# First graph layer: layer norm folded into the transposes on TensorE, bias as a product

### What is the reference?

```python
def _layernorm(x, axis=-1, eps=1e-05):
    m = jnp.mean(x, axis=axis, keepdims=True)
    v = jnp.var(x, axis=axis, keepdims=True)
    return (x - m) / jnp.sqrt(v + eps)

def _L0_gnn_ref(hidden, mask, W_w, W_b, a_w, a_b):
    h = jnp.einsum('bnd,ed->bne', hidden, W_w) + W_b
    Dh = h.shape[-1]
    a1, a2 = (a_w[:Dh], a_w[Dh:])
    e = h @ a1
    f = h @ a2
    logits = e[:, :, None] + f[:, None, :] + a_b[0]
    u = mask * jnp.exp(logits)
    a = u / jnp.sum(u, axis=2, keepdims=True)
    h_prime = jnp.einsum('bnm,bmd->bnd', a, h)
    return h_prime

h = jnp.maximum(_layernorm(x, axis=-1), 0.0)
x = x + _L0_gnn_ref(h, adj, ...)          # layer 0, attention over the edges
h = jnp.maximum(_layernorm(x, axis=-1), 0.0)
x = x + _L1_gnn_ref(h, adj, nodemask, ...)  # layer 1, five GRU steps
...                                       # layers 2 and 3 in the same form
```

### Which lines change?

For the first layer, GpSimd builds a diagonal matrix of `rstd` for each graph, and TensorE multiplies x by it, which transposes and scales in one; a second product adds a weight matrix whose columns are all `-mean`, times the same diagonal. ScalarE applies the relu while it keeps the result, and copies the mean with its sign changed. The bias row (b0 + 0.5, with zeros in the two columns that belong to the exponents) is split into two fp32r rows in the preparation and put into the projection's PSUM region by a product with `ones2`, whose first two rows are ones. Each row of the softmax sums to one, so the bias passes through the aggregation unchanged. The last step then adds to x itself; the copy `x + b0` on GpSimd is gone, as are `nmr` on VectorE in this layer and one small copy in `finish`. The waits of the later layers count without the first layer's `ln_h`.

```diff
             def ln_pow(ph):
...
-                    back(pool, ln_h, t - 1)
+                    if ph == A_PH:
+                        back(pool, a_diag, t - 1)
+                    else:
+                        back(pool, ln_h, t - NG - 1)
+                        if t < NG + 2:
+                            pool.wait_ge(a_diag, t - 1)
...
-            def x_plus_b(g, b, _):
-
-                pool.wait_ge(w_small, 16 * len(W_SMALL))
-                pool.wait_ge(x_ld[b], (g - b) * 8 + 16)
-                back(pool, a_x1, g - 1)
-                pool.tensor_tensor(xb_s[:, b], x_all[:, g], bcast(b0row[:, :]), ALU.add).then_inc(a_xb, 1)
+            def diagonals(g, b, _):
+
+                pool.wait_ge(ln_rstd, g + 1)
+                back(pool, a_T, g - 1)
+                pool.tensor_tensor(diag_s[:, b], bcast(ident[:, :]), along(rstd[:, b]), ALU.mult).then_inc(a_diag, 1)
...
-            sweep((1, [(-1, x_plus_b), (4, ln_pow(A_PH)), (-3, deg_pow)]), (1, [(4, ln_pow(B_PH))]))
+            sweep((1, [(4, ln_pow(A_PH)), (3, diagonals), (-3, deg_pow)]), (1, [(4, ln_pow(B_PH))]))
...
-                dve.tensor_scalar(b0row[:, :], b0row[:, :], 0.5, None, ALU.add)
+                dve.tensor_scalar(b0row[:, 0:P], b0row[:, 0:P], 0.5, None, ALU.add)
+                dve.memset(b0row[:, P:P + 2], 0.0).then_inc(p_b0, 1)
+                dve.wait_ge(p_b0, 1)
+                dve.tensor_copy(b0_rows[:, :], b0row[:, :]).then_inc(p_b0, 1)
+                dve.wait_ge(p_b0, 2)
+                dve.tensor_tensor(b0row[:, :], b0row[:, :], b0_rows[:, :].bitcast(F32), ALU.subtract).then_inc(p_b0, 1)
+                dve.wait_ge(p_b0, 3)
+                dve.tensor_scalar(b0_rows[:, :], b0_rows[:, :].bitcast(F32), ident[:, 0:1], None, ALU.mult).then_inc(p_b0, 1)
+                dve.wait_ge(p_b0, 4)
+                dve.scalar_tensor_tensor(b0_rows[:, :], b0row[:, :], ident[:, 1:2], b0_rows[:, :].bitcast(F32),
+                                         ALU.mult, ALU.add).then_inc(p_b0, 1)
...
-                dve.tensor_copy(den, agg[:, :, :, P])
+                dve.tensor_tensor(den, agg[:, :, :, P], ef[:, g].rearrange("p (k j) -> p k j", j=2), ALU.mult).then_inc(a_s1, 1)
...
-                dve.wait_ge(a_s3, 2 * g + 1)
-                dve.tensor_tensor(small[:, b, 2], small[:, b, 2], ef[:, g], ALU.mult).then_inc(a_s1, 1)
...
-                dve.wait_ge(a_xb, g + 1)
...
-                                                    small[:, b, 4, j:j + 1], xb_s[:, b, j], ALU.mult, ALU.add)
+                                                    small[:, b, 4, j:j + 1], x_all[:, g, j], ALU.mult, ALU.add)
...
-                            (-2, by_pairs(finish)), (3, by_pairs(ln_shift(A_PH))), (0, take_edges), (2, prepare_more)]),
+                            (-2, by_pairs(finish)), (0, take_edges), (2, prepare_more)]),
...
+                    act.activation(flat(hT_s[:, b]), ps[:, 0], ACT.Relu).then_inc(a_hT, 1)
+                else:
+                    act.activation(hT_all[:, g], ps[:, 0], ACT.Copy).then_inc(a_hT, 1)
+
+            def minus_mean(g, b, _):
+
+                act.wait_ge(ln_mv, g + 1)
+                back(act, a_T, g - 1)
+                act.activation(nmr[:, b], mv[:, b, :, 0], ACT.Copy, scale=-1.0).then_inc(ln_nmr, 1)
...
-            sweep((1, [(2, prepare), (0, keep_adjT), (1, lambda g, b, _: keep_T(g, b, 0)), (0, exps), (3, ln_apply(A_PH, h_s, free_h))]),
+            sweep((1, [(2, prepare), (0, keep_adjT), (1, lambda g, b, _: keep_T(g, b, 0)), (0, exps), (3, minus_mean)]),
...
                 for j in range(GW):
-                    last = pe.transpose(ps[:, 0, j * P:(j + 1) * P], h_s[:, b, j], ident[:, :])
+                    o = ps[:, 0, j * P:(j + 1) * P]
+                    if layer == 1:
+                        last = pe.transpose(o, h_s[:, b, j], ident[:, :])
+                    else:
+                        pe.matmul(o, x_all[:, g, j], diag_s[:, b, j], start=True, stop=False)
+                        last = pe.matmul(o, nmr[:, b, j:j + 1].to_broadcast([P, P]), diag_s[:, b, j], start=False, stop=True)
...
-                for j in range(GW):
-                    o = (j % 2) * 256
-                    last = pe.matmul(ps[:, 2 + 4 * b + j // 2, o:o + P + 2], hT_s[:, b, j], W0e[:, :], start=True, stop=True)
+                if isinstance(g, int) and g == 0:
+                    pe.wait_ge(p_b0, 5)
+                for k in range(2):
+                    bank = ps[:, 2 + 4 * b + k].rearrange("p (j e) -> p j e", e=256)[:, :, 0:P + 2]
+                    pe.matmul(bank, ones2[:, :], bcast(b0_rows[:, :], 2), start=True, stop=False)
+                    for j in range(2):
+                        last = pe.matmul(bank[:, j], hT_s[:, b, 2 * k + j], W0e[:, :], start=False, stop=j == 1)
```

More of the change, by code:

```diff
@@ L85, in build @@
         c0 = sb("c0", [P, 2])
-        b0row = sb("b0row", [P, P])
+        b0row = sb("b0row", [P, P + 2])
+        b0_rows = sb("b0_rows", [P, P + 2], F32R)
         ab = sb("ab", [P, 1])
@@ L147, in build @@
         p_ahi = sem("prep_act_high")
-        p_ce = sem("prep_output_bias")
+        p_ce, p_b0 = sem("prep_output_bias"), sem("prep_first_bias")
         dve_met, pool_met, sp_met = sem("vector_waits_met"), sem("gpsimd_waits_met"), sem("sync_waits_met")
@@ L157, in build @@
         a_proj, a_exp, a_Y, a_agg = sem("a_projected"), sem("a_exps"), sem("a_Y"), sem("a_aggregated")
-        a_edges, a_xb, a_s1, a_s2, a_s3 = sem("a_edges"), sem("a_xb"), sem("a_den"), sem("a_rden"), sem("a_scale")
+        a_edges, a_diag, a_s1, a_s2, a_s3 = sem("a_edges"), sem("a_diagonal"), sem("a_den"), sem("a_rden"), sem("a_scale")
         a_x1 = sem("a_x1")
@@ L206, in build @@
         W_SMALL = [(r_qb, qb_in.partition_broadcast(P)), (r_kb, kb_in.partition_broadcast(P)),
-                   (ab[:, :], ab_in.partition_broadcast(P)), (b0row[:, :], b0_in.partition_broadcast(P)),
+                   (ab[:, :], ab_in.partition_broadcast(P)), (b0row[:, 0:P], b0_in.partition_broadcast(P)),
                    (b2row[:, :], b2_in.partition_broadcast(P)), (ce[:, :], fpb_in.partition_broadcast(P))]
@@ L212, in build @@
         out_dram = out.rearrange("(g j) n d -> n g j d", j=GW)
-        adj_s, h_s, hT_s, adjT_s, xb_s = work[0], work[1], work[2], work[3], work[4]
+        adj_s, h_s, hT_s, adjT_s, diag_s = work[0], work[1], work[2], work[3], work[4]
         gate_r, gate_z, pre_n, cand_n, diff, _, new_h = work
@@ L442, in stage @@
                     dve.wait_ge(ln_rstd, t + 1)
-                    back(dve, ln_h, t - 1)
+                    back(dve, ln_h, t - NG - 1)
+                    if t < NG + 2:
+                        dve.wait_ge(a_T, t - 1)
                     if gcn:
@@ L758, in keep_T @@
                     back(act, a_proj, g - 1)
-                dst = flat(hT_s[:, b]) if layer == 0 else hT_all[:, g]
-                act.activation(dst, ps[:, 0], ACT.Copy).then_inc(a_hT, 1)
+                    act.activation(flat(hT_s[:, b]), ps[:, 0], ACT.Relu).then_inc(a_hT, 1)
[5 more added lines that the diff above has]
+                act.activation(nmr[:, b], mv[:, b, :, 0], ACT.Copy, scale=-1.0).then_inc(ln_nmr, 1)
             def keep_adjT(g, b, _):
@@ L995, in transposes @@
                 t = g + NG * layer
-                pe.wait_ge(ln_h, t + 1)
+                if layer == 1:
+                    pe.wait_ge(ln_h, g + 1)
+                else:
+                    pe.wait_ge(a_diag, g + 1)
+                    pe.wait_ge(ln_nmr, g + 1)
                 back(pe, a_hT, t)
                 for j in range(GW):
-                    last = pe.transpose(ps[:, 0, j * P:(j + 1) * P], h_s[:, b, j], ident[:, :])
+                    o = ps[:, 0, j * P:(j + 1) * P]
+                    if layer == 1:
+                        last = pe.transpose(o, h_s[:, b, j], ident[:, :])
+                    else:
+                        pe.matmul(o, x_all[:, g, j], diag_s[:, b, j], start=True, stop=False)
+                        last = pe.matmul(o, nmr[:, b, j:j + 1].to_broadcast([P, P]), diag_s[:, b, j], start=False, stop=True)
                 last.then_inc(a_T, 1)
@@ L1117, in d_agg @@
                 pe.wait_ge(d_adjT, g + 1)
-                pe.wait_ge(ln_h, NG * D_PH + g + 1)
+                pe.wait_ge(ln_h, NG * (D_PH - 1) + g + 1)
                 back(pe, d_HTk, g - 1)
@@ L1186, in transpose_he @@
                 bank = 5 - g % 2
-                pe.wait_ge(ln_h, NG * E_PH + g + 1)
+                pe.wait_ge(ln_h, NG * (E_PH - 1) + g + 1)
                 back(pe, e_o, g - 2)
```

### Where does the old version spend its time?

How to read it: one execution, slowest core, us unless ns; L and a number is a source line. 1 busy time by engine, 2 the same in 40 slices (tenths; PEclk the granted TensorE clock), 3 DMA queues, 4 the chain that set the end, 5 groups by cost and what they waited for, 6 DMA issues and landing times.

```text
span 997.8 us, 18638 instructions
## 1 busy us (share of the span) xinstructions
PE 904.1 (91%) x5433; PEld 768.0 (77%) x5433; DVE 749.1 (75%) x2717; ACT 782.5 (78%) x1581; POOL 654.1 (66%) x560
## 2 busy tenths in 40 slices
PE   4777689999999999999999878499999999999997
PEld 3667568888888888888888677377777788777896
DVE  4798866666666666666689999488888788888885
ACT  3799787777777777777766579499989898898996
POOL 2477535655555656565666657388878888888896
PEclk9999999999999999999999979799999999999999
DMA  7240000000000000000000022000000100000000
GB/s 201 69 131 25 1 1 1 1 1 1 1 1 1 2 1 1 1 1 1 1 1 22 22 68 82 14 14 25 26 26 25 46 26 25 25 25 26 26 25 22
DMA packets 48139, 25.36 MB, mean 25 GB/s; under 512 B 2852, under 2 KB 47607, under 8 KB 48039
## 3 DMA queue, kind: packets, MB, share of 16 engines
q1 hardware_dynamic: 46768, 23.44, 8.3%
q10 hardware_dynamic: 1078, 0.53, 0.2%
q0 software_dynamic: 192, 0.20, 0.1%
HBM read 18.92 MB, written 4.19 MB: 23 GB/s over the span
## 4 chain that ended last, share of the span: by engine, by line
PE 46%; POOL 24%; ACT 10%; DVE 9%; issue 9%; SPq 1%; DMA 1%; POOLq 0%; DVEq 0%; ACTq 0%
POOL edges L396 11%; PE ps L1047 11%; PE ps L1049 11%; PE ps L1048 11%; POOL gT_all L389 6%; PE ps L1100 6%; POOL edges L389 5%; ACT work L733 3%; PE ps L1079 3%; DVE bn L426 2%; ACT hT_all L860 1%; ACT work L779 1%; POOL work L403 1%; DMA hT_all<-in_L_gnn_fc_w 1%; PE ps L1169 1%
## 5 line engine op out<-in xcount | busy, mean ns | idle before, releaser
L371 POOL TENSOR_TENSOR work<-hT_all,work 128x512 f32<-128x512 f32 x80 | 120.6, 1508 | 181.4 <-ACT work L825 181.4
L1047 PE MATMUL ps<-split,gru_w 128*128 128x512 f32 x480 | 197.4, 411 | 1.4 <-DVE split L574 1.4
L1049 PE MATMUL ps<-split,gru_w 128*128 128x512 f32 x480 | 190.1, 396 | 0.0
L1048 PE MATMUL ps<-split,gru_w 128*128 128x512 f32 x480 | 190.0, 396 | 0.0
L1169 PE MATMUL ps<-hT_all,edges 128*128 128x128 f32 x1024 | 141.1, 281 | 11.4 <-ACT edges L895 11.3
L1169 PEld LDWEIGHTS ps<-hT_all,edges 128*128 128x128 f32 x1024 | 125.4, 191 | 22.7 <-ACT edges L895 20.2
L396 POOL TENSOR_TENSOR edges<-edges,small 128x512 f32<-128x512 f32 x128 | 134.4, 1050 | 10.8 <-DVE small L654 10.8
L375 POOL TENSOR_TENSOR work<-work 128x512 f32<-128x512 f32 x80 | 129.1, 1614 | 6.3
L597 DVE SCALAR_TENSOR_TENSOR work<-ps,gate_b,work 128x512 f32<-128x512 f32 x80 | 60.0, 751 | 78.7 <-ACT work L817 78.5
L349 POOL TENSOR_TENSOR rstd<-ve,half 128x4 f32<-128x4 f32 x64 | 66.4, 1038 | 78.7 <-DVE ve L436 59.9
L649 DVE TENSOR_REDUCE small<-edges 128x4 f32<-128x512 f32 x128 | 86.8, 678 | 41.3 <-ACT edges L889 41.0
(11 more groups left out here) (166 smaller groups left out, 2275.5 us busy)
## 6 DMA issues: line engine op xcount, KB each, us to landing
gT_all<-in_adj SPq DMA_DIRECT2D x32, 256.0 KB, 2.9
x_all<-in_x SPq DMA_DIRECT2D x16, 256.0 KB, 3.3
work<-in_adj SPq DMA_DIRECT2D x16, 256.0 KB, 2.8
out_x<-x_all SPq DMA_DIRECT2D x16, 256.0 KB, 2.6
gru_w<-split SPq DMA_DIRECT2D x64, 4.0 KB
gru_w<-gru_w SPq DMA_DIRECT2D x64, 4.0 KB
hT_all<-in_L_gnn_fp_w ACTq DMA_DIRECT2D x1, 512.0 KB, 8.2
hT_all<-in_L_gnn_fc_w SPq DMA_DIRECT2D x1, 512.0 KB, 8.3
```

Source lines behind the costliest of these rows:

```text
L371: pool.tensor_tensor(flat(diff[:, b]), hT_all[:, g], flat(cand_n[:, b]), ALU.subtract).then_inc(c_d, 1)
L1047: pe.matmul(ps[:, bank], hi, split[:, b, src], start=start, stop=False)
L1048: pe.matmul(ps[:, bank], lo, split[:, b, src], start=False, stop=False)
L1049: return pe.matmul(ps[:, bank], hi, split[:, b, src + 1], start=False, stop=stop)
```

### What were the times without the change?

| what | value |
|---|---|
| time, median of 3 | 999.85 us |
| the profiled execution | 999.65 us, span 997.8 us |
| preparation | 0 to 31.8 us |
| 60 to 80 us (first layer): TensorE products / weight loads busy | 14.71 / 13.42 of 20 us |
| 60 to 80 us: VectorE / ScalarE / GpSimd busy | 18.10 / 19.84 / 16.30 of 20 us |
| granted TensorE clock, 32 to 40 / 60 to 80 / 80 to 100 us | 0.80 / 1.00 / 0.91 |
| 107 to 137 us (second layer's norm): TensorE / VectorE / ScalarE busy | 22.77 / 23.47 / 27.01 of 30 us |

### What did the forecast say?

TensorE was to bound the first layer at 4.49 us per group instead of ScalarE's 3.98. Period +7 us, preparation +1.3, lower clock at the start about 1, together +9.5 with nothing given back: 1009.5 us, range 1005 to 1016.

### Did it help?

Run time went up by 0.57%.

The kernel takes 1006.1 us after the change (median of 6 runs, 1004.55 to 1008.28) against 999.86 us before (998.98 to 1002.39, 6 runs): ratio 1.0057, 95% interval 1.004 to 1.0075. It is 6.2 us slower. The profiled execution took 1006.27 us, with a span of 1004.4 us.

What follows compares the result with a forecast made beforehand.

Steps and rivals of the forecast that it cites:

- TensorE becoming the limit: First layer: TensorE needs 4.49 us per group after the change and becomes the limit, 0.5 us above the old period.
- 7 us for the period: First layer: the longer period over some 12 to 13 groups before the next layer takes over costs +7 us.
- 1.3 for the preparation: Preparation: five operations more, about 0.3 us each, stand ahead of TensorE's start, +1.3 us.
- 1 for the start: First transposes run at a lower granted clock, where the added products cost about 1 us more.
- nothing given back: After the first layer: no time is regained later, since the second layer's work is the same.
- the forecast's other way: First layer: full products cost little more than transposes, VectorE limits, 996 us; faster by over 0.2% given 0.05.
- VectorE at 3.6: First layer: VectorE would be the limit at about 3.6 us if full products cost little more than transposes.
- The new period: First layer, per group: TensorE's 2.76 + 1.33 + 0.40 = 4.49 us, against the old 3.98 us.
- The products of x: First layer: eight full fp32 products replace four transposes of h, 0.225 us each, 1.80 us per group, 1.33 more.
- The bias products: First layer: two fp32r products with 260 columns, about 0.20 us each, 0.40 us together per group.
- The adjacency transposes: First layer: TensorE needs 0.49 us for the four of a group.
- a round of waits: Aggregation over VectorE's finish and statistics, GpSimd's power and diagonals to a transposition two groups on: 4.5 to 4.6 us.

### Why the prediction came out right, and where its steps missed

The time was forecast at 1009.5 us (1005 to 1016) and measured at 1006.1: slower, as forecast, and inside the range. The mechanism, TensorE becoming the limit because of the full products, is what the runs show. The size is in part luck: the forecast added 7 us for the period, 1.3 for the preparation and 1 for the start (9.3, written as 9.5) and nothing given back, and three of these four missed.

**The main cause is TensorE.** Four transposes of h (0.47 us a group) became eight full fp32 products (1.78 us), with which the norm is applied, and TensorE, which had been busy 14.7 of 20 us, is busy 20.0 of 20 in the first layer, while ScalarE fell from 19.8 to 12.6. With eight such products of h in place of the four transposes of the kernel before, and nothing else changed, it took 1007.74 us (ratio 1.0093, interval 1.0057 to 1.0128), as slow as with the whole change; with the bias part of the change alone it took 1001.11 us (0.9995 to 1.0024), no difference that can be measured. With the mean's four products left out of the changed kernel it took 997.15 us (ratio 0.997, interval 0.9958 to 0.9981), faster than before. One full fp32 product of 128 columns takes 0.22 us at the full granted clock, 2.4 GHz: 0.22 * 2400 / 128 = 4.1 cycles a column. The Trainium skill, page "FP8 and Floating Point Precision", section "TensorE Precision Notes", has true FP32 as four passes through the array, and the trace agrees. The transposes, with one record each and 0.47 / 4 = 0.12 us, took half. So the forecast's other way, in which full products cost little more than transposes, did not come.

**Moving the limit off ScalarE was worth next to nothing.** The period was 3.98 us with ScalarE as the limit. With only four products a group TensorE isn't the limit any more, and VectorE stops the steady period at 3.91 (3.79 on average from group 0 to 12). So what ScalarE gave up returned 0.07 us a group in the steady stretch and 0.2 on average, as long as GpSimd builds the diagonals beside VectorE's work. The forecast had VectorE at 3.6 and missed that VectorE's `edges` takes 0.83 instead of 0.42 us beside them. The median of this kernel is 3.5 us below the kernel before; its traced execution was the slowest of ten, 999.29 us, so the trace does not show where all of that comes from.

**The new period was forecast at 4.49 us and is 4.26.** The products of x were sized right (1.80 against 1.78). The bias products were taken at 0.20 us each, from the mean duration of a GRU product's record (0.396 us for 512 columns), and cost 0.12: aggregation, bias and projection together take 2.04 us where 2.20 was forecast. Records overlap, and the spacing of their starts is what counts. The GRU's products in the timeline of the kernel before start 0.23 us apart:

```profile
138.46 0.39 PE L1047 MATMUL ps<-split,gru_w 128*128 128x512 f32 x1
138.69 0.39 PE L1048 MATMUL ps<-split,gru_w 128*128 128x512 f32 x1
```

An estimate from these two rows for 260 columns is 0.23 * 260 / 512 = 0.12 us, as measured. The adjacency transposes take 0.44 instead of 0.49. The forecast also had a round of waits, from an aggregation over VectorE and GpSimd to a transposition two groups on, at 4.5 to 4.6 us. It never showed: the period is shorter, and TensorE has no idle time from 40 to 100 us. So 12 groups cost (98.46 - 47.29) - (88.44 - 40.64) = 3.4 us, where 7 were forecast.

**The longer preparation was right.** Five small VectorE operations ahead of TensorE's start were forecast at 1.3 us; the first product comes 3.63 instead of 2.30 us after the step they follow. With them moved behind the rest, it is 2.29 us again and the kernel takes 1004.7 us. (The traced run was also 0.98 us late before it reached them. The step they follow starts at 28.45 to 30.74 us in the traces of the seven kernels, which have the work ahead of it in common.)

**The filling of the pipeline was missed.** The forecast gave the start only 1 us, for products at a lower clock. But four groups' products stand ahead of the first aggregation: it comes 13.15 us after the first product instead of 8.81, 4.3 us more, and TensorE is busy all of the 13.15 us where it was busy 6.83 of the 8.81. The clock has a part in it: TensorE waits 4.46 us before the layer, its first products then take 0.43 instead of 0.22 us, and with nine products whose result is never read put into that wait the first aggregation came 11.41 us after the first product, 1.7 us sooner, and the kernel took 1002.9 us. The kernel before also ran its first products at the lower clock (0.81 on average over its 8.81 us, 0.83 over the 13.15 after); what it would gain from the same products was not tried, so how much of the difference of 4.3 us is the clock stays open. The Trainium skill, page "TensorE: Matmul & The Clock Gate", section "What's actually happening", has the array at 1.2 GHz after idling and at 2.4 GHz when busy; the trace agrees, in that the products' time halves.

**Something was given back, where nothing was expected.** From group 12's aggregation to the GRU the kernel after needs 145.23 - 98.46 = 46.8 us, before 49.2: 2.4 us less. With the bias part of the change alone it is 47.2, with the full products alone 49.6, so the bias part gives most of it. A part can be seen in the timeline of the kernel before:

```profile
99.36 1.27 POOL L357 TENSOR_TENSOR work<-x_all,b0row 128x512 f32<-128x512 f32 x1
99.57 1.08 DVE L550 TENSOR_TENSOR small<-small,gT_all 128x4 f32<-128x4 f32 x1
```

A 128x4 product of VectorE's finish, 0.16 us by itself, ends only with GpSimd's `x + b0` beside it, and the last aggregation waits for that finish. That is 0.9 us. The kernel with the full products alone has it twice in this stretch (1.28 and 1.07 us); the kernel after and the one with the bias part alone, in which `x + b0` is gone, do not have it there. What gives the rest was not tried apart. Part of it can be the clock, which stood at 0.91 from 80 to 100 us before and at 1.00 after (though also at 1.00 with the full products alone, which gained nothing there).

The terms of the traces together: 1.3 + 4.3 + 3.4 - 2.4 = 6.6 us; the medians differ by 6.2, and the two traced spans by 1004.4 - 997.8 = 6.6 (the 0.98 us by which the traced run was late is set off by a stretch from the GRU on that is as much shorter, 859.17 against 860.15 us). The forecast was 3 us too high because two terms were too high (the period at 7 for 3.4, and nothing for the 2.4 given back) and one too low (the start at 1 for 4.3).

### What carries over to other kernels?

Before work is moved from a full engine to one with room, add it up on the receiver with the price it has there: here 0.47 us of transposes became 1.78 us of products, with 0.24 us for the bias 1.55 us more a group against 1.2 us of room, and little could be won, since VectorE stood right behind ScalarE (a steady period of 3.91 against 3.98 us). Size pipelined products by the spacing of their starts, not by the duration of a record. And count the filling of the pipeline by itself: what every group pays once in the steady state is paid four times in a row here before the first result, and the first time at the lower clock, as the engine had waited 4.46 us.

### What was not expected of the hardware?

Some of VectorE's operations end only when GpSimd's operation beside them has ended. In the kernel after, a 128x4 product of VectorE (L565) takes 0.16 us where it starts ahead of GpSimd's 128x512 operation, and 1.04 us where it starts behind it. Beside GpSimd's 128x4 power (L355) it keeps its 0.16 us; the timeline:

```profile
61.59 0.16 DVE L565 TENSOR_TENSOR small<-small,gT_all 128x4 f32<-128x4 f32 x1
61.69 1.04 POOL L362 TENSOR_TENSOR work<-ident,rstd 128x512 f32<-128x512 f32 x1
61.79 1.13 DVE L568 SCALAR_TENSOR_TENSOR x_all<-ps,small,x_all 128x128 f32<-128x128 f32 x4
...
65.83 1.04 POOL L362 TENSOR_TENSOR work<-ident,rstd 128x512 f32<-128x512 f32 x1
65.85 1.04 DVE L565 TENSOR_TENSOR small<-small,gT_all 128x4 f32<-128x4 f32 x1
66.93 1.13 DVE L568 SCALAR_TENSOR_TENSOR x_all<-ps,small,x_all 128x128 f32<-128x128 f32 x4
...
103.24 1.01 POOL L355 TENSOR_TENSOR rstd<-ve,half 128x4 f32<-128x4 f32 x1 [2.24 <-DVE ve L441]
...
103.56 0.16 DVE L565 TENSOR_TENSOR small<-small,gT_all 128x4 f32<-128x4 f32 x1
```

The Trainium skill, page "GPSIMD Engine Reference", section "Specifications", has the two engines share SBUF interfaces, with contention for VectorE instructions with two SBUF inputs or in a 2-port mode. The trace agrees for the 128x512 operation: L565 has two tensor inputs in SBUF, and L568, which reads one of its two from PSUM, takes 1.13 us beside GpSimd's 128x512 operation at 61.79 and without it at 66.93. In the kernel after this cost nothing, as TensorE was the limit; with the mean's product left out each steady period of 3.91 us holds one such wait, 0.4 us in `edges`, and in the kernel before the 0.9 us near the layer's end are one.
